# Where a head's softmax sums are inverted, and where GpSimd multiplies by the inverse

**Profiler page.** The page is one execution under the profiler, slowest core; times in us unless marked ns, Lnnn a source line. Parts: engine busy times, 40 slices in busy tenths (PEclk is TensorE's granted clock), DMA queues, the critical chain, the costliest instruction groups (busy, mean ns, idle before and its releaser), DMA issues. The chain is left out here.

```text
span 687.5 us, 15551 instructions; the slowest of 8 cores (681.5 to 687.5 us)
## 1 busy us (share of the span) xinstructions
PE 639.0 (93%) x4680; PEld 400.4 (58%) x4680; DVE 496.6 (72%) x719; ACT 374.4 (54%) x701; POOL 529.8 (77%) x311
## 2 busy tenths in 40 slices
PE   0789999989999999999999999999999999999875
PEld 0367777768756555555555555555555555455642
DVE  3897678648957778778687787786876867557684
ACT  2564434321157667666676676666766767765222
POOL 1977777916679999999999999898898988921245
PEclk9999999999979999999999999999999999999995
DMA  8910324465570230321302303203023000000012
GB/s 236 304 46 0 123 93 145 173 173 161 176 169 13 60 78 2 78 57 23 79 13 67 79 2 77 60 22 78 19 62 79 2 9 10 3 9 10 0 46 78
DMA packets 24336, 50.10 MB, mean 73 GB/s; under 512 B 4960, under 2 KB 7520, under 8 KB 22816
## 3 DMA queue, kind: packets, MB, share of 16 engines
q1 hardware_dynamic: 24256, 49.11, 25.7%
HBM read 31.79 MB, written 14.68 MB: 68 GB/s over the span
## 5 line engine op out<-in xcount | busy, mean ns | idle before, releaser
L215 DVE TENSOR_REDUCE maxima<-banks 128x1 f32<-128x1024 f32 x234 | 277.3, 1208 | 100.5 <-PE banks L172 100.4
L915 ACT ACTIVATE p_exponentials<-banks 128x512 f32<-128x512 f32 x512 | 277.3, 595 | 131.5 <-PE banks L973 131.0
L950 POOL TENSOR_TENSOR p_exp_sums<-p_exp_sums,p_exponentials 128x1024 f32<-128x1024 f32 x120 | 282.4, 2385 | 1.5 <-ACT p_exponentials L915 0.6
L981 PE MATMUL banks<-p_exponentials,v 128*32 128x256 f32 x2048 | 137.7, 387 | 0.0
L981 PEld LDWEIGHTS banks<-p_exponentials,v 128*32 128x32 f32 x2048 | 53.8, 109 | 68.2 <-issue 46.3
L973 PE MATMUL banks<-rows_of_head 98*128 98x512 f32 x256 | 89.0, 430 | 2.4 <-DVE p_ones L825 2.4
L950 POOL TENSOR_TENSOR p_exp_sums<-p_exponentials 128x1024 f32<-128x1024 f32 x30 | 70.8, 2381 | 25.8 <-ACT p_exponentials L915 25.8
L973 PE MATMUL banks<-p_q_rows,p_k_rows 98*128 98x512 f32 x256 | 87.4, 423 | 1.8 <-ACT p_exponentials L915 1.8
L172 PE MATMUL banks<-p_k_rows,p_q_rows 96*128 96x512 f32 x256 | 72.8, 399 | 0.0
L973 PEld LDWEIGHTS banks<-rows_of_head 98*128 98x128 f32 x256 | 44.6, 194 | 35.1 <-issue 29.4
L973 PEld LDWEIGHTS banks<-p_q_rows,p_k_rows 98*128 98x128 f32 x256 | 43.3, 189 | 35.4 <-issue 30.2
(11 more groups left out here) (132 smaller groups left out, 818.3 us busy)
## 6 DMA issues: line engine op xcount, KB each, us to landing
p_k_rows<-scratch_k SPq DMA_DIRECT2D x24, 256.0 KB, 4.5
rows_of_head<-scratch_k SPq DMA_DIRECT2D x21, 256.0 KB, 4.7
scratch_k<-p_rotated_hi SPq DMA_DIRECT2D x8, 512.0 KB, 3.3
scratch_k<-p_rotated_then_lo SPq DMA_DIRECT2D x8, 512.0 KB, 4.5
p_cos_sin_cos<-in_rope SPq DMA_DIRECT2D x4, 768.0 KB, 9.9
rows_of_head<-scratch_q SPq DMA_DIRECT2D x24, 128.0 KB, 4.7
p_q_rows<-scratch_q SPq DMA_DIRECT2D x24, 128.0 KB, 4.7
x<-in_x SPq DMA_DIRECT2D x8, 256.0 KB, 11.9
```

Source lines behind the costliest of these rows:

```text
L215: dve.tensor_reduce(mx[:, h % 2, r // 2, r % 2:r % 2 + 1], scores, AX.XY, ALU.max).then_inc(used, 1)
L915: act.activation(ex[:, kt % RING, c * 512:(c + 1) * 512], p_b[:, half % E_BANKS, :], ACT.Exp, scale=SCALE).then_inc(exp_done, 1)
L950: pool.tensor_tensor(dst, first, ex[:, k % RING, :], ALU.add).then_inc(added, 1)
L981: mm = pe.matmul(p_o[c * HD:(c + 1) * HD, :], v_all[:, kt, h * HD:(h + 1) * HD], ex[:, kt % RING, c * QC:(c + 1) * QC], start=(kt == 0), s ...
```

**Starting point.**

| what | value |
|---|---|
| time, median of 3 runs | 690.97 us (688.53 to 691.85) |
| time of the profiled execution | 689.33 us |
| its span on core 2, the slowest | 687.5 us |
| spans of the eight cores | 681.5 to 687.5 us |
| attention phase of core 2, about | 190 to 638 us |
| busy: TensorE, GpSimd, VectorE, ScalarE | 93%, 77%, 72%, 54% |

**Task.**

```
x = x + 0.5 * ffn(layernorm(x))      # int8 quantised rows times an int8 weight, scaled, plus bias
x = x + attention(layernorm(x))      # 16 heads of 32, rotary q and k, softmax over 2048 keys
x = x + 0.5 * ffn(layernorm(x))
```

**Change tried.** VectorE inverts a head's sums in two pieces of 128 columns, not in four of 64. It does so two heads later: behind the maximum of tile 3 (pair 1) and behind that of tile 4 (the first of pair 2). The sums of head 14, which has no next but one head, are inverted in head 15 at tiles 8 and 10. GpSimd's multiply for head h-2 moves, within head h, from the front to behind the fourth of the ten adds. The waits inside `invert_piece` and `normalise` stay as they are; `PIECES` becomes 2 and `PIECE` 128.

```diff
-    TURN_PAIR, SPLIT_ADD = MAX_PAIR + 1, 5
+    TURN_PAIR, NORMALISE_ADD, SPLIT_ADD = MAX_PAIR + 1, 3, 5
     TILE_SUM_PAIR, SUM_PAIR, COPY_PAIR = 1, 2, 3
-    INVERT_PAIRS = (3, 4, 5, 6)
-    PIECES = len(INVERT_PAIRS)
+    INVERT_AFTER, INVERT_LAST_AFTER = (3, 4), (8, 10)
+    PIECES = len(INVERT_AFTER)
...
                     if slot_of(h, kt):
                         next_maximum(*slot_of(h, kt))
-                    if h > 0 and j in INVERT_PAIRS and kt == 2 * j:
-                        invert_piece(h - 1, INVERT_PAIRS.index(j))
+                    if h > 1 and kt in INVERT_AFTER:
+                        invert_piece(h - 2, INVERT_AFTER.index(kt))
+                    if h == H - 1 and kt in INVERT_LAST_AFTER:
+                        invert_piece(h - 1, INVERT_LAST_AFTER.index(kt))
...
         for h in range(H - 1):
-            if h > 1:
-                normalise(h - 2)
             if 1 <= h <= N3:
...
                 pool.tensor_tensor(dst, first, ex[:, k % RING, :], ALU.add).then_inc(added, 1)
+                if n == NORMALISE_ADD and h > 1:
+                    normalise(h - 2)
                 if n == SPLIT_ADD:
```

**After the run.** About level: a run takes 0.38% less time than it did.

The changed kernel takes 687.13 us (median of 12 runs, 685.8 to 688.4), the kernel before 689.3 us (12 runs, 688.17 to 691.97). The ratio is 0.9962 with a 95% interval of 0.9947 to 0.9977: 1.6 to 3.7 us faster, where 5.25 were forecast. The profiled execution took 686.12 us, with spans of 678.9 to 683.6 us.

A forecast was written before the change was run, and what follows sets the result against it. TensorE was taken to bound attention, losing 0.43 us a head to inverses between the maxima. Terms -5.59 - 0.20 + 0.54 = -5.25 us took the median from 690.97 to 685.7 us, range 683.6 to 688.6.

The forecast's parts named there:

- TensorE is held in pairs 4 and 6 by the inverses between the maxima: Pairs 3 to 7: inverses delay a buffer TensorE needs; moving them gains 0.43 us in each of 13 heads.
- 5.59 + 0.20: Gain from moving inverses out of pairs 3 to 6: 5.59 us over heads 1 to 13, 0.20 in head 14.
- The inverse of 128 columns: VectorE, pairs 1 and 2: taken as 0.95 us, between measured 64 and 256 columns; cost there 0.
- The cover in pair 2: How late pair 2's second maximum may still become without costing TensorE time: 0.25 us.
- The rival of the late maximum: Pair 2's second maximum comes too late for TensorE: 1.9 us lost half-way to the upper end, 687.6 us; chance 0.08.
- The multiply behind the fourth add: GpSimd's multiply among the adds is covered by idle time: cost 0, otherwise up to 0.76 us a head.
- the stores in SyncE's queue: Four product stores moved later leave the queue near 455.9, 3.5 us before the maximum rows: cost 0.
- The last head: Two longer inverses in the VectorE chain TensorE waits for: +0.41 each, 0.14 swallowed each time, +0.54 us.
- the rival called the lock: Head 14's multiply beside VectorE's adds in the last head makes the third low part 0.76 us later, 686.5; chance 0.12.
- my cases: Forecast 0.70, multiply against VectorE adds 0.12, late second maximum 0.08, nothing gained 0.05, slower through late stores 0.05.
- The sum: Whole kernel: -5.59 - 0.20 + 0.54 = -5.25 us, with nothing for the tail.

The follow-up runs named there:

- e3: Kernel before, with only GpSimd's multiply moved, behind the third add of the next but one head; inverses stay. Ratio 0.9991 to the kernel before.
- e5: Changed kernel, with both 128-column inverses behind the maximum of tile 4 in heads 2 to 14. Ratio 1.0078 to the kernel before.
- e8: Changed kernel again, unedited, for a second profile. Ratio 0.9967 to the kernel before.
- e4: Changed kernel, with head 14's multiply also waiting until VectorE's tenth add of the last head is done. 687.66 us, ratio 0.9959 to the kernel before.
- e1: Changed kernel, with head 14's two inverses in the last head at tiles 6 and 12 instead of 8 and 10. 685.01 us, ratio 0.9919 to before.
- e2: Kernel before, with the last head's four 64-column inverses placed two and two at tiles 8 and 10. 695.3 us, ratio 1.0066 to the kernel before.
- e6: Changed kernel, with the last head's inverses at tiles 6 and 12 and the third low part moved from pair 5 to 4. 683.64 us, ratio 0.9894.
- e7: Changed kernel, inverses still at tiles 8 and 10, with only the third low part moved from pair 5 to pair 4. 684.65 us, ratio 0.9923.

**Why the prediction was right or wrong, point by point.**

- *TensorE is held in pairs 4 and 6 by the inverses between the maxima*: right; the window of five pairs came to the forecast 15.27 us. The heads gave 5.71 us against 5.59 + 0.20, and e3, with the multiply's move alone, gained none of it. Head 0, a stretch of the trace in which the suspected cause was absent, was the best witness.
- *The inverse of 128 columns*, interpolated at 0.95 us: 0.94. The cover in pair 2 was said to be 0.25 us and is 0.32 (e5). The rival of the late maximum was priced for 12 heads; there are 13 (2 to 14).
- *The multiply behind the fourth add, and the stores in SyncE's queue*: no cost, as said (e3; 4.1 us between stores and maximum rows, where 3.5 + 0.3 of later start were said). GpSimd's split in head 14 came late, too, VectorE waiting 1.67 us for it, but TensorE started head 15 without a wait for its rows.
- *The last head*: this is the step that failed. I wrote "+0.54; bounds +0.3 and +0.8", and it is +0.87 on the cores with a steady clock and +2.2 or +3.7 on the others. Three terms stand in place of one. The longer inverses cost 0.33, less than 0.54, since the second adds of both pairs lost all of their wait for exponentials (0.23 us each, the adds taking 2.21 to the next start instead of 2.44), not 0.14. The multiply beside the adds costs 0.53; that was the rival called the lock, with 0.12 of the chances and 0.76 us, and it happened, at 0.53 us. Here the Trainium skill's page SBUF — State Buffer ("Who interferes with whom") was the better guide: a VectorE instruction with two SBUF inputs contends with a GpSimd instruction that reads SBUF. The rows agree, 2.82 against 2.29 us and 1.51 against 0.74. Their starts fit an order in which the first add holds the multiply back and the multiply then the second add.
- *The clock*: in none of my cases. I had read the granted clock as 1.00 in the windows of the heads and never asked what a longer wait of TensorE would do to it. Where it falls, the last head is 1.3 or 2.8 us longer. The 1.3 us are given back in the tail (on seven of the eight cores of the changed kernel, e8 and e4 that have them), the 2.8 us are not. By these sums the slowest core of the profiled execution, core 3, owes nothing of its time to the clock in the last head; in that of e8 the slowest, core 0, has the longer fall. How often the longer fall meets the slowest core is not shown.
- *The sum*: direction and place right, -5.25 us forecast, some 2.6 measured. In the means over the cores, last head and tail together went from 79.5 to 82.0 us, 2.5 more, and head 0 took 0.4 more. Of the 2.5, 0.87 are the longer wait, which e1 takes away, and 0.35 are the longer fall on one core of eight. The rest, some 1.3, lies in the tail, which is 0.8 us longer although it gave the shorter falls back; in e1, without any fall in the last head, it is 1.0 us longer. I had put the tail at nothing, and why it grew is open. Both tail and head 0 vary from core to core in every kernel (49.7 to 53.9 and 30.4 to 34.3 us).
- *The time*: 687.13 us lies in the range of 683.6 to 688.6, and that is in part luck. I had added up from 690.97, the median of three runs; twelve gave 689.3. Counted from there, the range would end at some 686.9.

Open: the mean of the tail over the cores is 51.3 and 51.5 us in the two kernels with the old heads' length and an undisturbed last head (before, e3), 51.9 in e2, and 52.0 to 52.9 in those with shorter heads or with e5's longer ones. The length of a core's tail goes with the place where the granted clock falls in it: in the kernel before, 49.7 to 51.0 us on the four cores where it first falls more than 30 us into the tail, 52.5 to 52.6 on the four where it falls some 15 us into it. What shifts that place was not tested.

**What to carry to other kernels.**

An engine that is busy for 100% of a window can still be losing time inside its groups: compare the lengths of equal groups, and look for a stretch that lacks the suspected cause. Before moving work, follow it into the first and the last round of the loop; an odd place that is worth nothing in the steady state can hold a wait, and a wait of TensorE that grows from 1.4 to 2.2 us may cost more than its own length through the clock. Add such a loss up to the end of the kernel before you count it: here half a microsecond's wait and a short fall of the clock were partly or wholly made up in the tail. Where another engine waits for one piece of a list, do that piece first: moving one low part gained 1.6 us and made the place of the inverses indifferent.

**What the runs showed of the hardware that I had not expected.**

How often the granted clock fell to half behind the wait before the third low part, by the length of that wait, one profiled execution each:

| wait of TensorE | kernels | cores on which the clock fell |
|---|---|---|
| none | e6, e7 | 0 of 16 |
| 1.36 us | before, e1, e3 | 0 of 24 |
| 1.69 us | e4 | 2 of 8 |
| 2.22 to 2.23 us | changed, e8, e5 | 11 of 24 |
| 2.24 to 2.25 us | e2 | 8 of 8 |

With equal waits it falls on some cores and not on others, and on different ones in the next execution. When it has fallen, the last head is longer by 1.3 to 1.5 us or by 2.8 us, and nothing in between in the changed kernel, e4, e5 and e8; e2 has 2.3 to 2.4 us more than before in all, of which 0.9 are the wait.

One fall can stand in for another. In the changed kernel, e8 and e4, eight cores have the shorter fall in the last head. On seven of them the clock then stays up at the tail's wait of 2.4 us, where it falls on every other core of these three kernels, and last head and tail together take 81.6 us (in e4 81.3), as on most of the cores without a fall. That is no rule: in e6 and e7, which have no fall in the last head, the clock stays up at that wait on nine of sixteen cores too.
